# Direct f32 products in place of split ones in a three-stage transformer kernel

### What is the reference?

```python
lin = lambda mix, W: (x + (prev - x) * mix) @ W.T      # layer 1: prev is the row before
r, a, g = sigmoid(lin(x_r, W_r)), sigmoid(lin(x_a, W_a)), sigmoid(lin(x_g, W_g))
decay, k, v = exp(-softplus(lin(x_w, W_w))), tanh(lin(x_k, W_k)), lin(x_v, W_v)
state = state * decay_t + (a * k * v)_t                # a scan along the rows
y = (group_norm(r * state) * gn_w + gn_b) * g @ W_out.T + b_out

# layers 2 and 4: top 2 of 8 experts, xs = x * weight of the expert
h = silu(xs @ w1[e].T + b1[e])
y += (h @ w2[e].T + b2[e]) * (xs @ w3[e].T + b3[e]) * mask
z = silu(x @ sw1.T) * (x @ sw2.T) @ sw3.T              # shared products

# layer 3: attention, 16 heads of 8, rotary angles on q and k
q, k, v = x @ Wq.T + bq, x @ Wk.T + bk, x @ Wv.T + bv
out = softmax(q @ k.T / sqrt(8)) @ v @ Wo.T + bo
```

### What does the change do?

Experts, shared products and the projections of keys, queries and values become single f32 matmuls on the uncut weights and inputs; the arrays of their high and low parts and the operations that made them go. Only the projections of layer one stay split, with their weight parts made by ScalarE and VectorE straight from the loaded weights. The biases of the output products and of the values are added by a matmul of a row of ones instead of by VectorE or GpSimd. The order on VectorE, ScalarE and TensorE changes around chunk one of layer one and the first routing: chunk zero's scan comes ahead of the cutting of chunk one's input, the second mix moves from GpSimd to VectorE, the shared products of chunk zero come before its experts, and the norm of chunk one comes behind the first two expert inputs.

```diff
@@ layer one's weights
-            for i, m in enumerate(MIX):
-                nc.scalar.activation(WP[:, i, :], WA[:, i, :], ACT.Copy, scale=col(f"x_{m}")).then_inc(S["wp"], 1)
-            for i, half in enumerate(MIX_HALVES):
-                nc.scalar.activation(WPH[:, half, :], WP[:, half, :], ACT.Copy).then_inc(S["wph"], 1)
-                act.wait_ge(S["wx"], i + 1)
-                nc.scalar.activation(WXH[:, half, :], WX[:, half, :], ACT.Copy).then_inc(S["wxh"], 1)
+        def mix_high(act, i):
...
+            nc.scalar.activation(WPH[:, i, :], WA[:, i, :], ACT.Copy, scale=col(f"x_{MIX[i]}")).then_inc(S["wph"], 1)
+            nc.scalar.activation(WXH[:, i, :], WA[:, i, :], ACT.Copy, scale=OMX[:, i:i + 1]).then_inc(S["wxh"], 1)
+        def mix_low(dve, i):
+            for to, hi, scale, ready in ((WPL, WPH, col(f"x_{MIX[i]}"), "wph"), (WXL, WXH, OMX[:, i:i + 1], "wxh")):
+                dve.wait_ge(S[ready], i + 1)
+                nc.vector.scalar_tensor_tensor(out=to[:, i, :], in0=WA[:, i, :], scalar=scale, in1=hi[:, i, :].bitcast(f32),
+                                               op0=ALU.mult, op1=ALU.subtract).then_inc(S["wl"], 1)
@@ biases
+        def bias_matmul(bank, name, t):
+            row = ROWT[:, ROWS.index(name), :].unsqueeze(1).broadcast_to([1, t, D])
+            nc.tensor.matmul(bank[:, 0:t * D], ONES[:, :], row, start=True, stop=False)
@@ shared products, expert products, keys and queries
-            split_matmul(X1B[half][:, 0:width], WSHH[:, half, :], WSHL[:, half, :], xh, xl).then_inc(S["s1"], 1)
+            nc.tensor.matmul(X1B[half][:, 0:width], WSH[:, half, :], cols(XF, j), start=True, stop=True).then_inc(S["s1"], 1)
...
-            split_matmul(X1B[n % 2][:, 0:w], WEH[:, 0, e, :], WEL[:, 0, e, :], XMH[:, n % 2, 0:w], XML[:, n % 2, 0:w]
-                         ).then_inc(S["x1"], 1)
+            nc.tensor.matmul(X1B[n % 2][:, 0:w], WEXP[:, 0, e, :], XM[:, n % 2, 0:w], start=True, stop=True).then_inc(S["x1"], 1)
...
-            split_matmul(to, WEH[:, 1, e, :], WEL[:, 1, e, :], XMH[:, n % 2, 0:w], XML[:, n % 2, 0:w], start=False
-                         ).then_inc(S["x3"], 1)
+            nc.tensor.matmul(to, WEXP[:, 1, e, :], XM[:, n % 2, 0:w], start=False, stop=True).then_inc(S["x3"], 1)
...
-            split_matmul(bank, WBH[:, at + i, :], WBL[:, at + i, :], *xs).then_inc(S["use"], 1)
+            nc.tensor.matmul(bank, WB[:, at + i, :], x, start=True, stop=True).then_inc(S["use"], 1)
@@ the core's own columns of the input of attention, on VectorE
+        def own_features(dve, q):
+            dve.wait_ge(S["own"] if q > 1 else S["pick"], max(q - 1, 1))
+            filled(dve, 4 + q * OW // C)
+            nc.vector.scalar_tensor_tensor(out=XOF[:, :], in0=XB[:, q * OW:(q + 1) * OW], scalar=mark(q), in1=XOF[:, :],
+                                           op0=ALU.mult, op1=ALU.add).then_inc(S["own"], 1)
@@ the expert steps on VectorE
             gated(dve, first)
-            beside(first - 1, 0)
-            gated_low(dve, nc.vector, first)
             gated(dve, first + 1)
...
+            beside(first - 1)
             for n in range(first, end):
                 if n + 2 < end:
                     gated(dve, n + 2)
...
-                if n + 2 < end:
-                    gated_low(dve, nc.vector, n + 2)
...
+                if n > first:
                     product(dve, n - 1)
+                beside(n)
@@ GpSimd: weight parts, biases, the second mix and half of the inputs' low parts go
-            nc.gpsimd.tensor_tensor(WSHL[:, :, :], WSH[:, 0:4, :], WSHH[:, :, :], ALU.subtract).then_inc(S["shl"], 1)
-            for m in range(2):
-                if m == 1:
-                    a_mix(pool, nc.gpsimd, 1)
-                pool.wait_ge(S["eh"], m + 1)
-                nc.gpsimd.tensor_tensor(WEL[:, m, :, :], WEXP[:, m, :, :], WEH[:, m, :, :], ALU.subtract).then_inc(S["el"], 1)
...
             for n in range(NC * E):
-                if n + 3 < NC * E:
-                    gated_low(pool, nc.gpsimd, n + 3)
                 summed(pool, n)
@@ VectorE's order
             run(norm(dve, LANES[0], 0))
+            mix_low(dve, 0)
+            mix_low(dve, 1)
+            low(dve, 0, TURN_BANK[0])
             dve.wait_ge(S["ld_x1"], 16)
             norm_1 = norm(dve, LANES[1], 1)
-            some(norm_1, 7)
-            low(dve, 0, TURN_BANK[0])
+            for i in range(2, NM):
+                mix_low(dve, i)
+                some(norm_1, 4)
             run(norm_1)
-            low(dve, 1, TURN_BANK[1])
             a_alpha_k(dve, 0)
             a_scan(dve, 0)
+            low(dve, 1, TURN_BANK[1])
             a_mix(dve, nc.vector, 0)
+            expert_constants(dve)
             run(a_group_scale(dve, 0))
...
             norm_0 = norm(dve, LANES[0], 2)
-            some(norm_0, 12)
-            both(norm_0, a_group_scale(dve, 1))
-            low(dve, 2, TURN_BANK[2])
+            some(norm_0, 6)
+            a_mix(dve, nc.vector, 1)
+            run(norm_0)
+            expert_rows(dve)
+            run(a_group_scale(dve, 1))
             route = f_route(dve, 0)
-            some(route, 2)
+            some(route, 3)
             a_normed(dve, 1)
-            some(route, 2)
+            f_shared_mult(dve, 0, 0)
+            some(route, 3)
+            f_shared_mult(dve, 0, 1)
             a_add(dve, 1)
+            run(route)
+            f_shared_add(dve, 0)
             dve.wait_ge(S["ax"], 2)
-            both(norm(dve, LANES[1], 3), route)
+            norm_1 = norm(dve, LANES[1], 3)
             route = f_route(dve, 1)
             pieces = norm(dve, LANES[0], 4)
...
+            def keys_beside(n):
+                if n == -1:
+                    run(norm_1)
...
-            low(dve, 5, TURN_BANK[5])
...
+            for q in range(1, PARTS):
+                own_features(dve, q)
...
-            low(dve, 6, TURN_BANK[6])
```

More of the change, by code:

```diff
@@ L133, in program @@
         PRT = [sb(f"PRT{p}", [D, 3, C], bf16) for p in range(NC)] + [sb("PRTQ", [D, 5, OW], bf16)]
-        VSB = sb("VSB", [P, TB // 2, HEADS, 32])
-        VSA = WEXP[:, 0:2, :, :].rearrange("p m e d -> p (m e d)").rearrange("p (t h c) -> p t h c", t=TB // 2, h=HEADS)
-        VS = [VSA[:, t, :, :] for t in range(TB // 2)] + [VSB[:, t, :, :] for t in range(TB // 2)]
+        VSUMS = sb("VSUMS", [P, TB, HEADS, 32])
+        VS = [VSUMS[:, t, :, :] for t in range(TB)]
         PR = [t[:, :, :].rearrange("p a c -> p (a c)").rearrange("p (h q) -> p h q", h=HG) for t in (X3S, PRD)]
@@ L187, in program, with whole_of, split_of @@
         TILES_TO = [sum(CT[j] for j in NORMS[:n + 1]) for n in range(len(NORMS))]
[L188 to L195, removed]
+        def whole_of(n):
+            return cols(XB if n in (4, 5) else XF, NORMS[n])
+        def split_of(n):
+            return XAH[:, 1 + n * C:1 + (n + 1) * C], XAL[:, 1 + n * C:1 + (n + 1) * C]
         LANES = [Lane(sb, S[f"step{i}"], f"{i}", SQ[:, i * C:(i + 1) * C]) for i in range(2)]
@@ L323, in split_matmul, with back_matmul @@
             return nc.tensor.matmul(to, wl, xh, start=False, stop=stop)
-        def back_matmul(bank, lhs, rhs, t, halves=1):
+        def back_matmul(bank, lhs, rhs, t, halves=1, start=True):
             for i in range(t):
                 for h in range(halves):
-                    last = nc.tensor.matmul(bank[:, i * D:(i + 1) * D], lhs(h, i), rhs(h), start=(h == 0), stop=(h == halves - 1))
+                    last = nc.tensor.matmul(bank[:, i * D:(i + 1) * D], lhs(h, i), rhs(h), start=(start and h == 0),
+                                            stop=(h == halves - 1) if start else (i == t - 1 and h == halves - 1))
             return last
@@ L346, in a_project @@
                     pe.wait_ge(S["edge"], 2)
-            if p == 0 and i % (NM // 2) == 0:
-                pe.wait_ge(S["wxl"], 2 * i // NM + 1)
-                pe.wait_ge(S["wpl"], 2 * i // NM + 1)
+            if p == 0:
+                pe.wait_ge(S["wl"], 2 * (i + 1))
             if m == "v":
@@ L431, in a_out, with a_bias @@
             pe.wait_ge(S["yg"], p + 1)
-            back_matmul(GAB[p], lambda h, i: chunk(YG, p)[:, i * P:(i + 1) * P], lambda h: WA[:, NM, :], TC).then_inc(S["o"], 1)
+            back_matmul(GAB[p], lambda h, i: chunk(YG, p)[:, i * P:(i + 1) * P], lambda h: WA[:, NM, :], TC, start=False
+                        ).then_inc(S["o"], 1)
+        def a_bias(pe, p):
+            pe.wait_ge(S["dev"], p + 1)
+            pe.wait_ge(S["ld_r"], 16)
+            pe.wait_ge(S["ones"], 1)
+            bias_matmul(GAB[p], "b_out", TC)
         def a_add(dve, p):
             dve.wait_ge(S["o"], p + 1)
-            dve.wait_ge(S["xb"], p + 1)
             nc.vector.tensor_tensor(tiles(p), rows(GAB[p], p), tiles(p), ALU.add).then_inc(S["ax"], 1)
@@ L559, in f_shared_up @@
             width = CW[j]
-            xh, xl = cols(XFH, j), cols(XFL, j)
```

(123 more changed lines are left out.)

233 lines of the change are left out of this document (66 added, 167 removed), and 4 rows, old and new, of the table S.

### What does the profiler show before the change?

One profiled execution on the slowest core, in us unless ns is written; L12 is line 12 of the kernel. 1 busy time (PEld: TensorE's weight loads), 2 busy tenths in 40 slices (PEclk: granted clock), 3 DMA queues, 4 the chain that ended last, 5 costly groups with the idle time before them and its releaser, 6 DMA issues.

```text
span 261.7 us, 4537 instructions; the slowest of 8 cores (254.7 to 261.7 us)
## 1 busy us (share of the span) xinstructions
PE 221.9 (85%) x1632; PEld 155.8 (60%) x1632; DVE 176.9 (68%) x393; ACT 123.2 (47%) x247; POOL 70.3 (27%) x71
## 2 busy tenths in 40 slices
PE   0699967589998699999895894969999998999993
PEld 0686755578754356654485793625555554689772
DVE  4977498987759745679788920956777771056683
ACT  1637506504653535462662150026777777632561
POOL 3594142910016621155563260000000000000032
PEclk9999999959999869999999998688999999999998
DMA  6988000016300000000000585844000000000000
GB/s 158 137 242 240 4 0 0 1 45 150 88 1 0 3 0 1 0 0 3 0 3 0 117 214 147 181 159 89 3 3 3 0 3 4 0 3 1 3 0 20
DMA packets 11114, 13.23 MB, mean 51 GB/s; under 512 B 968, under 2 KB 9080, under 8 KB 10872
## 3 DMA queue, kind: packets, MB, share of 16 engines
q1 hardware_dynamic: 10037, 12.48, 19.8%
q10 hardware_dynamic: 1056, 0.47, 0.7%
HBM read 8.06 MB, written 3.08 MB: 43 GB/s over the span
## 4 chain that ended last, share of the span: by engine, by line
PE 54%; DVE 21%; issue 8%; DMA 7%; POOL 4%; ACT 4%; SPq 1%; ACTq 0%; DVEq 0%; POOLq 0%
PE BK L1034 7%; PE BK L1015 6%; PE BKP L317 5%; PE BKP L978 5%; PE BKP L321 4%; PE BKP L322 3%; PE BKP L323 3%; DMA WA<-in_w_a 3%; PE BKP L680 2%; PE BK L597 2%; ACT X3S L1023 2%; PE BK L680 2%; DVE XN L268 2%; DMA QH<-NGM 2%; DMA QH<-q_parts 2%
## 5 line engine op out<-in xcount | busy, mean ns | idle before, releaser
L987 DVE TENSOR_REDUCE MR<-BKP 128x1 f32<-128x1024 f32 x32 | 38.8, 1223 | 23.5 <-PE BKP L978 23.5
L714 POOL TENSOR_TENSOR Y<-Y,PRD 128x512 f32<-128x512 f32 (+1 forms) x17 | 19.3, 1134 | 110.3 <-DVE PRD L700 110.0
L317 PE MATMUL BKP<-CONST 128*128 128x128 f32 x252 | 34.5, 291 | 9.0 <-DMA CONST<-in_const 9.0
L317 PEld LDWEIGHTS BKP<-CONST 128*128 128x128 f32 x252 | 32.2, 204 | 9.9 <-DMA CONST<-in_const 9.0
L1015 PE MATMUL BK<-QH,SCR 128*128 128x256 bf16 x128 | 24.8, 282 | 4.3 <-DMA QH<-NGM 2.0
L625 ACT ACTIVATE WSPLIT<-XM 128x512 fp32r<-128x512 f32 (+1 forms) x24 | 13.4, 559 | 27.3 <-DVE XM L618 16.7
L978 PE MATMUL BKP<-SCR,QH 128*128 128x512 bf16 x64 | 21.1, 419 | 3.9 <-DMA QH<-q_parts 3.4
L1023 ACT ACTIVATE X3S<-BK 128x512 f32<-128x512 f32 x32 | 18.7, 596 | 8.1 <-PE BK L1015 7.8
L1015 PEld LDWEIGHTS BK<-QH,SCR 128*128 128x128 bf16 x128 | 9.8, 99 | 18.3 <-ACT X3S L1023 6.8
L1023 ACT ACTIVATE PRD<-BK 128x512 f32<-128x512 f32 x32 | 18.9, 598 | 3.1 <-PE BK L1015 2.7
L633 POOL TENSOR_TENSOR WSPLIT<-XM,WSPLIT 128x512 fp32r<-128x512 f32 x8 | 10.3, 1293 | 36.1 <-ACT WSPLIT L625 36.1
(11 more groups left out here) (262 smaller groups left out, 482.1 us busy)
## 6 DMA issues: line engine op xcount, KB each, us to landing
SCR<-QH SPq DMA_DIRECT2D x1, 1760.0 KB
k_parts<-PRT SPq DMA_DIRECT2D x4, 288.0 KB, 4.2
k_parts<-PRT SPq DMA_DIRECT2D x2, 576.0 KB, 7.6
SCR<-k_parts SPq DMA_DIRECT2D x4, 288.0 KB
SCR<-k_parts SPq DMA_DIRECT2D x2, 576.0 KB
X<-in_x SPq DMA_DIRECT2D x2, 256.0 KB, 5.3
COS<-in_cos SPq DMA_DIRECT2D x1, 512.0 KB, 5.9
SIN<-in_sin SPq DMA_DIRECT2D x1, 512.0 KB, 6.3
```

Source lines behind the costliest of these rows:

```text
L317: nc.tensor.matmul(bank[:, 0:D], IDENT, IDENT, start=True, stop=True)
L714: nc.gpsimd.tensor_tensor(Y[:, j % 2, 0:w], Y[:, j % 2, 0:w], PRD[:, e % 2, 0:w], ALU.add).then_inc(S["y"], 1)
L987: nc.vector.tensor_reduce(MR[:, r % 2, u % UNITS:u % UNITS + 1], MXB[u % 2][:, :, :], AX.XY, ALU.max).then_inc(S["mr"], 1)
```

### What were the times without the change?

| | before |
|---|---|
| time, median of 3 | 263.59 us |
| span of the profiled execution, slowest core | 261.7 us |
| TensorE busy | 221.9 us (85%) |
| VectorE busy | 176.9 us (68%) |
| ScalarE busy | 123.2 us (47%) |
| GpSimd busy | 70.3 us (27%) |
| chain that ended last | PE 54%, DVE 21%, issue 8%, DMA 7%, POOL 4%, ACT 4% |

### Faster or slower?

New time over old: 1.090, so slower.

The kernel takes 288.22 us (median of 5 runs, 286.72 to 289.53) against 264.05 us before: ratio 1.090, interval 1.082 to 1.098. It is slower by 24 us, where 248 us were forecast. The profiled execution took 286.72 us. In each of the five executions one to three pairs of neighbouring cores ran at a lower granted TensorE clock than the others (0.81 of 2.4 GHz for a long time in the profiled one, told from the mean clock of a core in the rest), and they are the slowest ones.

What follows compares the result with a forecast made beforehand. The prediction took three things to set the time: the chain to the first expert, sixteen expert steps on TensorE, and the chain from the last sum to attention. 263.6 - 10.5 - 3 - 2 = 248 us, range 241 to 255.

Steps and rivals of the forecast that it cites:

- 10.5, 3 and 2 us less: Savings forecast up to the first expert product (10.5), in the first expert stage (3) and before attention (2).
- the stages called unchanged: Attention and the last experts, after the first expert stage: claimed to stay as they are.
- VectorE's excess while GpSimd subtracts weight splits: Before the first expert: VectorE operations of 0.23 us taking 2.26 us, claimed to vanish with GpSimd's subtractions.
- the 7 us put on all such excess: Between 21 and 53 us: estimated total VectorE excess beside GpSimd's weight-split subtractions.
- the projections start some 3 us earlier: Start of projections: some 3 us before 15.02 us, as mix weights lose their steps through GpSimd.
- the first expert product starts near 55.6 us: Chain up to the first expert: 10.5 us less, after shared products, selector rows and second mix join VectorE's order.
- an expert step takes 3.1 us: TensorE's undisturbed expert step: about 3.1 us against 3.0, if the 0.2 us pause after the bias matmul goes.
- sixteen steps 5.4 us more at worst: First expert stage: 0.34 us more per step for two direct f32 products, if the pause stays.
- the first experts lose about 5.5 us of waiting: Stage of 65.5 us with about 60 us of TensorE work: waiting for ScalarE, subtractions and late VectorE goes; net 3 less.
- 2 us go before attention: Before attention: one subtraction gone and shorter feature picks give 2 us.
- The 3 us for the norm: First expert stage: norm of chunk one, behind the first two expert inputs, brings back about 3 us.
- The slower way that was named: Whole kernel: VectorE's longer order eats the early gain, products pay 5.4 us, 269 us; slower given 0.02.

### Why was the prediction wrong?

The main cause of the loss is TensorE's clock, which had no term in the forecast. The change moved the chain that sets the end onto TensorE (70% of it, 64% on an undisturbed core, against 54% before), and TensorE then ran below its full 2.4 GHz. From 40 to 110 us the granted clock was 0.64 on the slowest core and 0.84 on an undisturbed one, that is one without the 0.81 told below, against 0.90 on core 7 before. Two things lower it:

- Half clock, 1.2 GHz, after waits. The new order makes TensorE wait 2.46 us for the second mix at 36 us, 2.75 us for the norm of chunk one at 66 us and 3.00 us for the routing of chunk one at 89 us, with nothing to fill the time, and on an undisturbed core half clock set in near the end of each of them, for 13.7, 3.4 and 6.8 us. With matmuls on a constant put into those waits the undisturbed cores of the changed kernel took 257 to 263.5 us instead of 267 to 273. In the changed kernel with the start of before put back, such matmuls and a few more ahead of the first projection took the time from 286.5 to 270.9 us.
- A clock of 0.81 on pairs of neighbouring cores, from 18.5 to 179.5 us. The expert step then takes 4.0 us instead of the 3.31 of the change at full clock. In the profiled execution the slowest core at 0.81 took 284.7 us, and the slowest without it 272.9.

Laid end to end by the slowest cores of the profiled executions: 261.7 us before; 263.0 with the change, its waits filled and no 0.81 (1.3 us); 272.9 with the half clock (9.9 us); 284.7 with 0.81 as well (11.8 us). These are 23.0 of the 24 us.

The clock alone does not explain why nothing was gained. With the waits filled and no 0.81 the changed kernel took 264.6 to 265.64 us, 1.004 times the time before and not the 15.6 us less that were forecast, although its clock from 40 to 110 us was 1.00 on core 7 against 0.90 before. On core 7 the first expert product came 7.0 us earlier, the expert stage took 3.45 us more and the rest 3.2 us more; the forecast had 10.5, 3 and 2 us less. The dearer f32 products and the stages called unchanged used up the early gain, as the steps below show.

The Trainium skill, page "TensorE: Matmul & The Clock Gate", section "Seeing it yourself", tells of a peak-current limiter at 13/16 of the clock that takes a whole die once three of its cores run dense matmuls. The level agrees with the 0.81 of these traces. The extent does not: cores 0, 1, 4 and 5 were at 0.81 while 2, 3, 6 and 7, on the same two dies, were never, and with all eight cores busy the kernel before ran without it in 22 of 27 executions beside the experiments. The measurement decides.

What brings the 0.81 is known in part. It is not the f32 products: with the new order, but three short passes in place of each f32 product that the change brings, three of four executions had it. It goes with the new start, in which the first projections begin at 12.56 to 12.83 us on all cores of the changed kernel, against 14.8 to 16.1 before. Put alone into the kernel before, this start brought it in 4 of 4 executions; all kernels with this start had it in 17 of 23, those with the old start and another part of the change in 1 of 14, and the kernel before in 5 of 27. Which part of the start does it (the even beginning, four projections in a row, the loads held back) was not tried apart, and stays open.

Step by step:

- That VectorE's excess while GpSimd subtracts weight splits would vanish: right. The operation that took 2.26 us, while GpSimd subtracted from 45.68 to 48.03 us, takes 0.23; the 7 us put on all such excess were not measured. The Trainium skill, "SBUF — State Buffer", section "Who interferes with whom", has contention at the port pair that VectorE and GpSimd share, and only there, as an exclusive lock; the trace agrees as far as it goes, as the excess went with GpSimd's subtractions. Beside GpSimd's expert sums an excess is left: in the routing of chunk one two operations of 0.16 and 0.18 us took 1.08 and 1.25 us while GpSimd added (from 87.51 and 90.72 us on, 1.26 us each), and this routing is what TensorE waited 3.00 us for.
- That the projections start some 3 us earlier: about right, 12.56 us against 15.02 on core 7.
- That the first expert product starts near 55.6 us, 10.5 us earlier: wrong. It starts at 63.53 us on an undisturbed core, 2.7 us less than before, and at 67.19 on the slowest. With the waits filled it is at 59.25. So 4.3 of the missing 7.9 us are half clock, which slowed TensorE from the group norm's product behind the second mix (2.08 us) to the shared products (2.06 us each). The other 3.6 us are gain that was forecast and did not come; no run took them apart. The trace shows one place in that path: with the waits filled VectorE had the gates of chunk zero ready at 54.61 us, and TensorE took them at 56.26, behind matmuls on a constant that stood there before the change as well.
- That an expert step takes 3.1 us, and sixteen steps 5.4 us more at worst: mis-sized, as the worst case came. A step takes 3.31 us against 2.99, since the pause of 0.2 us behind the bf16 bias matmul stays (1.05 us for a product of 0.86), and sixteen times 0.32 is 5.1 us. With the f32 products alone in the order of before, the kernel took 269.33 us, 5.6 more.
- That the first experts lose about 5.5 us of waiting, get 3 us back for the norm of chunk one, and end 3 us shorter: wrong in sign. From the first product to the last down product it took 72.78 us on an undisturbed core and 86.38 on the slowest, against 64.50 on core 7 before, where half clock took 6.8 of these. At full clock throughout it was 61.4 us before (core 0), 65.9 with the f32 products alone and 67.95 with the change and its waits filled. So the dearer products cost 4.5 us there, the rest of the change 2.0 more, and on balance no waiting was saved. The 3 us for the norm had the wait right, 2.75 us, and left out the clock behind it.
- That 2 us go before attention, and that attention and the last experts stay as they are: wrong. On core 7 it is 130.97 us from the last down product to the end before and 130.99 after, but core 7 was the longest of the cores before; over the eight cores the median grew by 1.9 us. From the end of attention's last bf16 products to the end of the span it is 35.9 us on every core before and 38.0 on every core after. About 1.2 us of this are the eight steps of the last experts, 1.82 us each instead of 1.65, as their f32 products are dearer too; 0.7 us are the bias, now a matmul ahead of the output product of attention. The forecast had put both at nothing.
- The slower way that was named, 269 us, was VectorE's longer order with 5.4 us of dearer products. The second part is real; of the early gain part was left, 7.0 us with the waits filled; the clock was in neither the sum nor the range.

### What carries over to other kernels?

When a change shortens the engines around TensorE, ask where TensorE will now wait, and what the clock does behind that wait: a wait of 2.75 us was followed by 3.4 to 17.1 us at half clock, and useless matmuls in such waits were worth 15.6 us. Fillers (such useless matmuls) tuned for one order do not hold for the next, so move them with the waits, and see that they end when the wait does: here one row of them held TensorE for 1.65 us after the gates were ready. On all eight cores read the granted clock of each core before any instruction, and price TensorE's steps at the clock that the new order will get.

### What was not expected of the hardware?

- The time at half clock varies much after the same wait. Behind the norm of chunk one it lasted from 68.7 to 72.1 us on core 7 and from 67.2 to 84.3 on core 6 of one execution. In the change with the old start it lasted 17.1 us on core 2, though TensorE had no gap for 16 of them.
- The 0.81 comes in pairs of neighbouring cores (0 and 1, 2 and 3, 4 and 5, 6 and 7), one to three pairs at a time in the changed kernel, and other pairs in other executions; cores 0, 1, 4 and 5 had it while the other four, two on each die, did not. In the profiled execution it lasted some 161 us on each of four cores and ended between 179.3 and 179.6 us after the start on all of them.
- One and the same kernel, the change with its waits filled, took 264.6 to 265.64 us in executions without 0.81 and 274.44 to 295.21 in those with it.
